# A macaron block in one stream of units, with a token-major outer residual and the output projection ahead of the probability transposes

## The chip, the cores and the metric

The kernel runs on one core of a Trainium2 chip. The metric is the time of one execution on the device in microseconds (us); of several runs the median is taken.

## What is computed

The input x holds 4 sequences of 512 tokens with 128 features. Around one attention step stand two half-weighted passes through the same network of six layers:

```python
x = x + 0.5 * ffn_net(layernorm(x))
x = x + attn(layernorm(x), w_qkv, w_o)
x = x + 0.5 * ffn_net(layernorm(x))

# ffn_net, for i in range(6): (16 heads of 64, windows of 32 tokens)
x = attn_layer(shift_tokens(x), Wqkv[i], q_scale[i], k_scale[i], Wo[i]) + x
x = ffn_layer(shift_tokens(x), ln_g[i], ln_b[i], W1[i], b1[i], W2[i], b2[i]) + x
```

`attn_layer` is local attention with normalised, rotated queries and keys: each window of 32 tokens looks at itself and the window before. `ffn_layer` is a layernorm, a product with `W1` (128 x 682), exact gelu gating and a product with `W2`. `attn` in the middle has a softmax over the axis of heads, of which there is one, so every weight is 1: each token of a sequence gets the same vector, the sum of the sequence's normalised tokens times the value weights times `w_o`.

## The kernel before

**Units and slots.** A *unit* is 128 tokens of a sequence with half of the heads. A sequence of one layer has 8 units (`UPS`) and is called a sequence-layer (`it`, 48 of them), a layer has 32, a pass through the network 192 (`UPP`). Every engine runs its own loop, written out by hand, over *slots*, one per unit; in slot n the stages of several neighbouring units are worked on. The order of the statements in the body of that loop is the order of the engine's queue. There is no planner; engines meet at semaphores.

PE's slot (L1075 and following) is: query and key projection of unit n+2 (`project_qk`, L909 to L911), query transposes of n into PSUM tile `tr0` (L936), key transposes of n into `tr1` (L949), probabilities times values of n-2 (`weigh_values`, L1010), value projection of n into `tr0` (`project_v`), scores of n (L971), then **probability transposes of n-1 into `tr1`** (`prob_major`, L984), then **output projection of n-2 into `tr0`** (`project_out`, L1025). The FFN of a sequence-layer is laid between the slots behind its last unit, by slot numbers: token-major turn at 3 (L1033), statistics at 4, feature-major turn at 6 (L1039), the six products with `W1` at 8 (`gated`, L1057 to L1059), the product with `W2` at 9 (`down`, L1068), its addition at 10 (L824). Modulo 8 the gated slot is thus slot 0 of a later sequence-layer, and the two after it are slots 1 and 2.

ACT copies PSUM to SBUF: queries (L566), keys (L571), attention outputs `ot` (L602), values `vn` (L591), transposed probabilities `pt` (L596, at the end of its slot), and takes the exponentials (L582) and squares (L548). In a gated slot, behind `pt`, it loads the gelu table (L681), computes six gates (L631) and loads the old table again (L683). DVE does row maxima, differences (L769), row sums (L776), rotations (L741, L747), the additions to the residual (L787, L824), FFN statistics (L792), the gated products `hid` (L817). POOL normalises queries and keys (L463), finishes the rotation (L436) and scales the probabilities (L442). SP issues all DMAs.

**Waits that bear on the change.** `prob_major` waits for POOL's scaled probabilities and for the key copy that frees `tr1`. `project_out` waits for `ot` and for `vn` of unit n, the copy that frees `tr0`. `pt` waits for `prob_major`. In `gated` the second product waits for `pt` (it writes `tr1`), and the fourth and later ones wait for `hid` of three products before:

```python
if i == 1:
    pe.wait_ge(pt_ready, ONE + min(n, (p + 1) * UPP))
if i >= 3:
    pe.wait_ge(hid_ready, ONE + 2 * NCH * it + i - 2)
```

**Between the passes.** The slots run per pass: `slots(p)` begins 2 slots before the pass's first unit and ends 11 behind its last, so the pipeline of engines empties and fills again. The outer residual `x0` is feature-major, [128 features, 4, 512]. Its layernorm (`macaron_ln`, L885 on PE, L718 on DVE) centres by a product with a 128 x 128 matrix, squares on ACT, averages by one-column products (L892), takes the power on POOL, spreads the result over features by products with the identity (L898) and multiplies on DVE (L716). This is done for the four sequences together: at the start behind transposes of the loaded x, after pass one for the middle attention, and again for the second pass. The middle attention itself is a reduction and a few small products (L865, L1105 to L1111, L868). At the end x0 is transposed back, copied by ACT, and written by one DMA of 1 MB (L392).

## Time and profile before

| | |
|---|---|
| median of 3 runs | 3177.44 us (3176.27 to 3177.71) |
| the profiled execution | 3177.99 us |
| its span | 3176.2 us |
| mean granted clock of PE | 0.985 |
| PE busy | 94% of the span |
| DVE, ACT, POOL busy | 85%, 78%, 79% |

The span runs from the first to the last instruction; the execution's time has 1.8 us more around it. "Busy" is time in which an engine executes, so a share says nothing of which engine the others wait for: that is read from the waits and from windows of the timeline. PEld is the loading of weights, which runs beside products.

### The profile page before, as it was taken

Reading aid. Unit: us, or ns where it says so; the run is one execution under the profiler, and the core shown is the slowest. Engines: PE = TensorE matmul, PEld = TensorE weight load, DVE = VectorE, ACT = ScalarE, POOL = GpSimd, SP = SyncE. Lnnn points to the kernel's source line nnn. Section 1 sums busy time; section 2 is a strip of 40 time slices with the busy share of each in tenths; the row PEclk is TensorE's granted clock in tenths of the full one; section 3 lists DMA queues with packets and bytes.
Section 4 is the critical chain, followed back from the end, with each engine's and each line's share of the span. In section 5 each row is a group of like instructions: output and inputs, shape, how many; then the busy total and the mean of one; then the engine's idle time right before and its main releaser. Section 6 shows DMA issues by size and latency. Waiting matters only on the chain.

```text
span 3176.2 us, 150320 instructions
## 1 busy us (share of the span) xinstructions
PE 2993.6 (94%) x63234; PEld 2516.1 (79%) x63234; DVE 2691.3 (85%) x4787; ACT 2469.2 (78%) x5064; POOL 2524.2 (79%) x2558
## 2 busy tenths in 40 slices
PE   6999999999999999999779999999999999999996
PEld 4788888878878888888657888888888788888885
DVE  4988888888899889988559888888988998898884
ACT  4888788778878887887548888887888788878885
POOL 5987888888788888887449888878887888888773
PEclk8999999999999999999889999999999999999998
DMA  2221222222222222222112222222222222222221
GB/s 85 77 64 48 77 65 54 68 70 52 68 70 57 66 67 62 65 67 54 34 28 78 61 57 71 65 52 73 69 52 67 74 52 71 61 62 53 57 52 38
DMA packets 117862, 195.44 MB, mean 62 GB/s; under 512 B 23756, under 2 KB 36552, under 8 KB 117192
## 3 DMA queue, kind: packets, MB, share of 16 engines
q1 hardware_dynamic: 117192, 185.82, 22.3%
q8 instruction: 504, 8.26, 1.1%
q14 instruction: 166, 1.36, 0.1%
HBM read 33.71 MB, written 1.05 MB: 11 GB/s over the span
## 4 chain that ended last, share of the span: by engine, by line
PE 65%; DVE 16%; issue 8%; ACT 6%; POOL 2%; DMA 0%; DVEq 0%; ACTq 0%; SPq 0%; POOLq 0%
PE of_ps L1010 8%; PE tr L1025 8%; PE s_ps L971 8%; DVE ss_floor L754 6%; PE tr L984 5%; PE tr L909 4%; PE of_ps L1068 4%; PE qk_ps L909 3%; PE qk_ps L911 3%; PE qk_ps L910 3%; PE tr L936 3%; PE tr L949 3%; PE tr L911 2%; PE tr L910 2%; DVE den L776 2%
## 5 line engine op out<-in xcount | busy, mean ns | idle before, releaser
L436 POOL TENSOR_TENSOR rotated<-rotated 128x1024 f32<-128x1024 f32 x384 | 914.9, 2383 | 22.6 <-DVE rotated L747 22.6
L463 POOL TENSOR_TENSOR rotated<-rotated,rn 128x1024 f32<-128x1024 f32 x384 | 730.8, 1903 | 30.1
L442 POOL TENSOR_TENSOR prob<-prob,rden 128x512 f32<-128x512 f32 x384 | 439.9, 1146 | 291.8 <-DVE rden L779 286.5
L548 ACT ACTIVATE sq<-qk_ps 128x1024 f32<-128x1024 f32 x384 | 393.8, 1025 | 169.7 <-PE qk_ps L911 94.1
L741 DVE TENSOR_TENSOR rotated<-qk_ps,rot 128x1024 f32<-128x1024 f32 x384 | 468.4, 1220 | 63.8 <-ACT sq L548 45.0
L747 DVE TENSOR_TENSOR rotated<-qk_ps,rot 128x512 f32<-128x512 f32 x768 | 490.9, 681 | 0.0
L754 DVE TENSOR_REDUCE ss_floor<-sq 128x16 f32<-128x1024 f32 x384 | 464.0, 1208 | 0.3
L1010 PE MATMUL of_ps<-pt,vs 64*64 64x32 f32 x12288 | 391.2, 222 | 35.3 <-DVE fstat L792 27.8
L1025 PE MATMUL tr<-ot,wo 128*128 128x128 f32 x3072 | 411.3, 277 | 1.1 <-issue 1.0
L1010 PEld LDWEIGHTS of_ps<-pt,vs 64*64 64x64 f32 x12288 | 326.0, 134 | 106.0 <-issue 49.0
L596 ACT ACTIVATE pt<-tr 128x512 f32<-128x512 f32 x384 | 229.8, 598 | 207.2 <-PE tr L984 206.7
L971 PEld LDWEIGHTS s_ps<-kt,qt 64*32 64x32 f32 x24576 | 269.2, 105 | 149.0 <-issue 148.7
L1010 PE MATMUL of_ps<-pt,vn 64*64 64x32 f32 x12288 | 383.1, 219 | 0.0
L1025 PEld LDWEIGHTS tr<-ot,wo 128*128 128x128 f32 x3072 | 375.2, 192 | 3.6 <-issue 1.9
L909 PE MATMUL qk_ps<-wqkv_hi,xs_hi 128*128 128x512 f32 x768 | 335.4, 437 | 18.1 <-DVE rotated L747 14.3
L776 DVE TENSOR_REDUCE den<-prob 128x8 f32<-128x512 f32 x384 | 260.1, 677 | 98.2 <-ACT prob L582 98.2
L971 PE MATMUL s_ps<-kt,qt 64*32 64x64 f32 x24576 | 335.5, 224 | 6.4 <-issue 5.8
L582 ACT ACTIVATE prob<-prob 128x512 f32<-128x512 f32 x384 | 243.8, 635 | 118.3 <-DVE prob L769 118.2
L1010 PEld LDWEIGHTS of_ps<-pt,vn 64*64 64x64 f32 x12288 | 328.0, 135 | 0.0
L911 PE MATMUL qk_ps<-wqkv_hi,xs_lo 128*128 128x512 f32 x768 | 305.5, 398 | 0.0
L910 PE MATMUL qk_ps<-wqkv_lo,xs_hi 128*128 128x512 f32 x768 | 304.2, 396 | 0.0
L761 DVE TENSOR_REDUCE row_max<-s_ps 128x8 f32<-128x512 f32 x384 | 263.3, 686 | 42.4 <-PE s_ps L971 34.1
(137 smaller groups left out, 6946.2 us busy)
## 6 DMA issues: line engine op xcount, KB each, us to landing
vs<-vn SPq DMA_DIRECT2D x384, 192.0 KB, 2.5
vs<-vtail SPq DMA_DIRECT2D x384, 64.0 KB, 2.0
vtail<-vn SPq DMA_DIRECT2D x384, 64.0 KB, 2.2
staging<-layer_wqkv_dram SPq DMA_DIRECT2D x72, 256.0 KB, 3.0
wo<-layer_wo_dram SPq DMA_DIRECT2D x12, 512.0 KB, 3.9
xs<-xa SPq DMA_DIRECT2D x48, 128.0 KB, 2.3
fs<-xa SPq DMA_DIRECT2D x48, 128.0 KB, 2.3
xs<-xa SPq DMA_DIRECT2D x48, 127.8 KB, 2.4
```

The source lines that it names most:

```text
L436: nc.gpsimd.tensor_tensor(rot_c[h], rot_c[h], rot_s[h], ALU.add).then_inc(rot_added, 1)
L442: nc.gpsimd.tensor_tensor(prob[h][:, :, :], prob[h][:, :, :], rden[h][:, :].unsqueeze(2).to_broadcast([P, 2 * PAIRS, KEYS]), ALU.mult).the ...
L463: nc.gpsimd.tensor_tensor(folded, folded, rn[:, :].unsqueeze(2).to_broadcast([P, 2 * UH, DH]), ALU.mult).then_inc(qkn_ready, 1)
L741: nc.vector.tensor_tensor(rot_c[h], src, part(0, 0, DH), ALU.mult)
L747: last = nc.vector.tensor_tensor(rot_s[h][:, :, :, to:to + H2], src[:, :, :, lo:lo + H2], part(1, lo, H2), ALU.mult)
L754: nc.vector.tensor_reduce(ss_floor[:, :, 0], sq[:, :, :], AX_X, ALU.add).then_inc(summed, 1)
L909: nc.tensor.matmul(dst, hi, wqkv_hi[g % 2][:, cols], start=True, stop=False)
L910: nc.tensor.matmul(dst, hi, wqkv_lo[g % 2][:, cols], start=False, stop=False)
L911: return nc.tensor.matmul(dst, lo, wqkv_hi[g % 2][:, cols], start=False, stop=True)
L971: last = nc.tensor.matmul(s_ps[c * WIN:(c + 1) * WIN, hp, (2 * a1 + gg) * KEYS:(2 * a1 + gg + 1) * KEYS], qt[h][rows, a, w * WIN:(w + 1) * ...
L1010: last = nc.tensor.matmul(o_ps[hp * DH:(hp + 1) * DH, gg, at:at + WIN], (vn if ws else vs)[h][rows, 2 * a + hp, :], pt[h][rows, 2 * hp + a ...
L1025: last = nc.tensor.matmul(tr0[:, 0:P], wo[g % 2][:, h, a, :], ot[h][:, :, a, :], start=a == 0, stop=a == PAIRS - 1)
```

## The change

It has three parts.

1. **One stream.** `slots` runs once over all 384 units. Sequence-layer 24, the first of pass two, follows 23 without a drain. What stands between the passes is done for one sequence at a time, in slots 10 to 16 behind that sequence's last layer of pass one (`mid_of`), while other sequences' units run.
2. **A token-major outer residual.** `x0` is [128 tokens, 4, 4, 128 features], as it is loaded and stored. Its layernorm takes statistics on DVE (`token_statistics`, `token_variance`), the power on POOL (`token_deviation`), normalises on DVE (`token_white`), turns by four transposes on PE (`turn`) and copies back on DVE (`token_back`). Centring and mean matrices and ACT's part of it are gone. The half-weighted addition is `half_turn` on PE and `half_sum` on DVE; the middle attention is `token_sum` and `mix` on PE with `hidden_sum` and `mixed_sum` on DVE, with `w_qkv` and `w_o` multiplied into one matrix early in the stream. `token_sum`, `mix` and the second `turn` write `tr1` and wait for `pt` of the slot. At the start x is loaded by sequence, the constants have semaphores of their own, and the low halves of the first weights are made on DVE (`first_low`) instead of POOL. The output leaves by four DMAs, one per sequence.
3. **The order in a slot.** On PE `project_out(n - 2)` stands ahead of `prob_major(n - 1)`.

The core of the diff:

```diff
+HALF_AT, STATS1_AT, SUM_AT, MIX_AT, MIXED_AT, STATS2_AT, OUT_AT, BACK2_AT = 10, 11, 12, 13, 14, 14, 15, 16
...
-        x0 = sb("x0", [P, SEQS, SEQ])
+        x0 = sb("x0", [P, SEQS, TPS, P])
...
+        slots = range(-2, UNITS + TAIL)
+        def live(u):
+            return 0 <= u < UNITS
...
+        def mid_of(n, at):
+            it = ffn_of(n, at)
+            return it - MID if it is not None and MID <= it < MID + SEQS else None
+        def half_of(n, at):
+            it = ffn_of(n, at)
+            if it is not None and it >= LAST:
+                return SEQS + it - LAST
+            return mid_of(n, at)
...
+            out_rows = out.rearrange("(n p) d -> p n d", p=P)
+            for s in range(SEQS):
+                sp.wait_ge(half_added, SEQS + s + 1)
+                sp.dma_start(out_rows[:, s * TPS:(s + 1) * TPS, :], x0[:, s, :, :]).then_inc(out_done, 16)
...
+            def token_statistics(s, k):
+                for c in range(TPS):
+                    last = nc.vector.bn_stats(xstat[:, c, :], x0[:, s, c, :])
+                last.then_inc(xstat_ready, 1)
...
+            def token_white(s, k, i):
+                dve.wait_ge(xshift_ready, k + 1)
+                if i > 0:
+                    dve.wait_ge(xturned, i)
+                for c in range(TPS):
+                    last = nc.vector.tensor_scalar(xwhite[:, c, :], x0[:, s, c, :], xrstd[k % 2][:, c:c + 1], xshift[k % 2][:, c:c + 1],
+                                                   ALU.mult, ALU.add)
+                last.then_inc(xwhite_ready, 1)
+            def token_back(s, i, src):
+                dve.wait_ge(xturned, i + 1)
+                nc.vector.tensor_scalar(xa[:, s, :], src, 1.0, None, ALU.mult).then_inc(mac_ready, 1)
+            def half_sum(j):
+                dve.wait_ge(half_ps, j + 1)
+                halves = x0[:, j % SEQS, :, :].rearrange("p (a c) d -> p a (c d)", a=2)
+                nc.vector.scalar_tensor_tensor(halves, f_ps, 0.5, halves, ALU.mult, ALU.add).then_inc(half_added, 1)
+            def hidden_sum(s):
+                dve.wait_ge(hsum_ps, s + 1)
+                nc.vector.tensor_scalar(hsum[:, :], tr1[:, 0:1], 1.0, None, ALU.mult).then_inc(hsum_ready, 1)
...
+            def mixed_sum(s):
+                dve.wait_ge(mix_ps, s + 1)
+                nc.vector.tensor_tensor(x0[:, s, :, :], tr1[:, 0:P].unsqueeze(1).to_broadcast([P, TPS, P]), x0[:, s, :, :], ALU.add
+                                        ).then_inc(mix_added, 1)
...
+            def first_low(b):
+                cols = slice(BLOCK_ORDER[b] * HALF, (BLOCK_ORDER[b] + 1) * HALF)
+                dve.wait_ge(wqkv_hi_ready, b + 1)
+                nc.vector.tensor_tensor(wqkv_lo[0][:, cols], staging[b % 2][:, :], wqkv_hi[0][:, cols].bitcast(F32), ALU.subtract
+                                        ).then_inc(wqkv_split, 1)
...
+            for s in range(2):
+                dve.wait_ge(x_in[s], 16)
+                token_statistics(s, s)
+                token_variance(s)
+            dve.wait_ge(small_set, 5)
+            first_low(0)
+            first_low(1)
+            token_white(0, 0, 0)
+            token_back(0, 0, start_ps[0])
+            dve.wait_ge(x_in[2], 16)
+            token_statistics(2, 2)
+            token_variance(2)
+            token_white(1, 1, 1)
+            token_back(1, 1, start_ps[1])
+            dve.wait_ge(x_in[3], 16)
+            token_statistics(3, 3)
+            token_variance(3)
+            first_low(2)
+            first_low(3)
+            tokens_low(0)
+            token_white(2, 2, 2)
+            token_back(2, 2, start_ps[2])
+            token_white(3, 3, 3)
+            token_back(3, 3, start_ps[3])
+            first_low(4)
+            first_low(5)
...
+            for n in slots:
+                if (s := mid_of(n, SUM_AT + 1)) is not None:
+                    hidden_sum(s)
+                if (j := half_of(n, HALF_AT + 1)) is not None:
+                    half_sum(j)
+                if (s := mid_of(n, MIXED_AT)) is not None:
+                    mixed_sum(s)
+                if (s := mid_of(n, OUT_AT)) is not None:
+                    dve.wait_ge(mix_added, s + 1)
+                    token_white(s, SEQS + 2 * s + 1, SEQS + s)
+                if (s := mid_of(n, BACK2_AT)) is not None:
+                    token_back(s, SEQS + s, tr1[:, :])
...
+                if (s := mid_of(n, STATS1_AT)) is not None:
+                    dve.wait_ge(half_added, s + 1)
+                    token_statistics(s, SEQS + 2 * s)
+                if (s := mid_of(n, STATS2_AT)) is not None:
+                    dve.wait_ge(mix_added, s + 1)
+                    token_statistics(s, SEQS + 2 * s + 1)
...
+            def turn(i, dst):
+                pe.wait_ge(xwhite_ready, i + 1)
+                for c in range(TPS):
+                    last = nc.tensor.transpose(dst[:, c * P:(c + 1) * P], xwhite[:, c, :], ident[:, :])
+                last.then_inc(xturned, 1)
+            def half_turn(j):
+                s = j % SEQS
+                pe.wait_ge(xa_ready, ONE + (MID if j < SEQS else LAST) + s + 1)
+                for c in range(TPS):
+                    last = nc.tensor.transpose(f_ps[:, c // 2, c % 2 * P:(c % 2 + 1) * P], xa[:, s, c * P:(c + 1) * P], ident[:, :])
+                last.then_inc(half_ps, 1)
+            def token_sum(n, s):
+                k = SEQS + 2 * s
+                pe.wait_ge(pt_ready, ONE + n)
+                pe.wait_ge(xshift_ready, k + 1)
+                pe.wait_ge(zeros_ready, 5)
+                for c in range(TPS):
+                    nc.tensor.matmul(tr1[:, 0:1], x0[:, s, c, :], xrstd[k % 2][:, c:c + 1], start=c == 0, stop=False)
+                for c in range(TPS):
+                    last = nc.tensor.matmul(tr1[:, 0:1], ones[:, :], xshift[k % 2][:, c:c + 1], start=False, stop=c == TPS - 1)
+                last.then_inc(hsum_ps, 1)
+            def mix(n, s):
+                pe.wait_ge(pt_ready, ONE + n)
+                pe.wait_ge(hsum_ready, s + 1)
+                pe.wait_ge(mixt_ready, 1)
+                nc.tensor.matmul(tr1[:, 0:P], hsum[:, 0:1].to_broadcast([P, P]), mixT[:, :], start=True, stop=True).then_inc(mix_ps, 1)
...
+                if (s := mid_of(U, SUM_AT + 1)) is not None:
+                    pe.wait_ge(hsum_ready, s + 1)
+                if (s := mid_of(U, MIXED_AT)) is not None:
+                    pe.wait_ge(mix_added, s + 1)
+                if (s := mid_of(U, BACK2_AT)) is not None:
+                    pe.wait_ge(mac_ready, SEQS + s + 1)
...
-                    if live(p, n - 1):
-                        prob_major(p, n - 1)
-                    if live(p, n - 2):
-                        project_out(p, n - 2)
...
+                if (it := ffn_of(n, DOWN_AT)) is not None:
+                    down(n, it)
+                if live(n - 2):
+                    project_out(n - 2)
+                if live(n - 1):
+                    prob_major(n - 1)
+                if (it := ffn_of(n, TURN_AT)) is not None:
+                    if (j := half_of(n, HALF_AT + 1)) is not None:
+                        pe.wait_ge(half_added, j + 1)
+                    token_major(it)
...
+                if (j := half_of(n, HALF_AT)) is not None:
+                    half_turn(j)
+                if (s := mid_of(n, SUM_AT)) is not None:
+                    token_sum(n, s)
+                if (s := mid_of(n, MIX_AT)) is not None:
+                    mix(n, s)
+                if (s := mid_of(n, OUT_AT)) is not None:
+                    pe.wait_ge(pt_ready, ONE + n)
+                    turn(SEQS + s, tr1[:, :])
```

**The end of a gated slot on PE, before** (`tr` stands for `tr0` and `tr1`; the last row is the first product of `gated`):

```order
L909 MATMUL tr<-wqkv_hi,xs_hi 128x512
L910 MATMUL tr<-wqkv_lo,xs_hi 128x512
L911 MATMUL tr<-wqkv_hi,xs_lo 128x512
L971 MATMUL s_ps<-kt,qt 32x64 x32
L984 MATMUL tr<-ident,prob 128x128 x4
L1025 MATMUL tr<-ot,wo 128x128 x4
L1057 MATMUL of_ps<-fn_hi,w_hi 128x256
```

The same place on PE after the change (other line numbers, the same operations):

```order
L1000 MATMUL tr<-wqkv_hi,xs_hi 128x512
L1001 MATMUL tr<-wqkv_lo,xs_hi 128x512
L1002 MATMUL tr<-wqkv_hi,xs_lo 128x512
L1072 MATMUL s_ps<-kt,qt 32x64 x32
L1132 MATMUL tr<-ot,wo 128x128 x4
L1085 MATMUL tr<-ident,prob 128x128 x4
L1164 MATMUL of_ps<-fn_hi,w_hi 128x256
```

The four products with `ot` have moved ahead of the four transposes of `prob`, directly behind the scores; this holds in every slot. ACT's order at that place is the same in both, and after the change reads (`vn` is the copy that the products with `ot` wait for, `pt` the one that waits for the transposes):

```order
L629 ACTIVATE ot<-of_ps 128x512
L618 ACTIVATE vn<-tr 128x512
L623 ACTIVATE pt<-tr 128x512
L712 ACT_TABLE_LOAD
L658 ACTIVATE gate<-of_ps,vecs 128x256
L658 ACTIVATE gate<-tr,vecs 128x256 x2
```

So the table load stands behind `pt` still, and `pt` behind transposes that now come last on PE.

**The middle on PE, before**, from the last product with `W2` of pass one:

```order
L1068 MATMUL of_ps<-hid,w 128x256 x6
L888 MATMUL tr<-x,centre_mat 128x512 x2
L888 MATMUL s_ps<-x,centre_mat 128x512 x2
L892 MATMUL tr<-mean_mat,rotated 128x1 x8
L892 MATMUL s_ps<-mean_mat,rotated 128x1 x8
L898 MATMUL tr<-ident,mac_rstd 128x128 x8
L898 MATMUL s_ps<-ident,mac_rstd 128x128 x8
L1105 MATMUL tr<-ident,wqkv_rows 128x128
L1106 MATMUL tr<-ident,wo_rows 128x128
L1109 MATMUL tr<-hsum,wvT 128x4
L1111 MATMUL of_ps<-vsum,woT 128x4
```

After the change one sequence's `token_sum` (L981, L983) at the end of its slot:

```order
L1072 MATMUL s_ps<-kt,qt 32x64 x32
L1132 MATMUL tr<-ot,wo 128x128 x4
L1085 MATMUL tr<-ident,prob 128x128 x4
L981 MATMUL tr<-xrstd,x 128x1 x4
L983 MATMUL tr<-xshift,ones 128x1 x4
L1000 MATMUL qk_ps<-wqkv_hi,xs_hi 128x512
```

The eight one-column products now stand between the transposes of one slot and the query projection of the next, in a slot that works on three other units.

## Rows read from the trace of the kernel before

**Rows 1.** The page's first part: busy time, share of the span, instructions.
```profile
PE 2993.6 (94%) x63234; PEld 2516.1 (79%) x63234; DVE 2691.3 (85%) x4787; ACT 2469.2 (78%) x5064; POOL 2524.2 (79%) x2558
```
**Rows 2.** Windows: length, then PE, PEld, DVE, ACT, POOL busy, clock, DMA; then L618.
```profile
164.50:1543.10 1378.60, 1334.89 (x28857) 1125.41 (x28852) 1217.79 (x2169) 1117.37 (x2299) 1146.94 (x1157) 1.00 0.24 63
1543.10:1748.00 204.90, 166.12 (x2815) 135.03 (x2796) 132.68 (x229) 115.22 (x236) 114.28 (x117) 0.88 0.17 44
...
L618 ACT ACTIVATE fd<-of_ps,vecs x23: 773/780/782, 164.5 to 1543.1; 128x512 f32<-128x512 f32 x23
```
**Rows 3.** PE's waits: total us, times, longest.
```profile
PE tr L909 <- ACT qt L566: 32.3, 85, 1.4
PE of_ps L1010 <- DVE fstat L792: 27.8, 46, 0.6
PE tr L984 <- POOL prob L442: 23.3, 25, 2.0
```
**Rows 4.** Timeline of a gated slot's end: start, length, engine, line; waited in brackets.
```profile
736.90 0.59 ACT L591 ACTIVATE vn<-tr 128x512 f32<-128x512 f32 x1
737.33 0.66 PE L984 MATMUL tr<-ident,prob 128*128 128x128 f32 x4
737.82 1.06 PE L1025 MATMUL tr<-ot,wo 128*128 128x128 f32 x8
738.02 0.60 ACT L596 ACTIVATE pt<-tr 128x512 f32<-128x512 f32 x1 [0.53 <-PE tr L984]
738.63 1.28 ACT L681 ACT_TABLE_LOAD   x1
739.93 0.47 ACT L631 ACTIVATE gate<-of_ps,vecs 128x256 f32<-128x256 f32 x1
740.43 0.48 DVE L817 SCALAR_TENSOR_TENSOR hid<-of_ps,vecs,gate 128x256 f32<-128x256 f32 x1 [0.92 <-ACT gate L631]
740.97 0.19 PEld L1057 LDWEIGHTS of_ps<-fn_hi,w_hi 128*128 128x128 f32 x1 [0.18 <-DVE hid L817]
```
**Rows 5.** Timeline, value copies and probability transposes of two other slots.
```profile
716.67 0.59 ACT L591 ACTIVATE vn<-tr 128x512 f32<-128x512 f32 x1
717.09 0.66 PE L984 MATMUL tr<-ident,prob 128*128 128x128 f32 x4
...
723.56 0.59 ACT L591 ACTIVATE vn<-tr 128x512 f32<-128x512 f32 x1
723.83 0.66 PE L984 MATMUL tr<-ident,prob 128*128 128x128 f32 x4
```
**Rows 6.** Timeline, DVE in the slot behind the gated one.
```profile
747.93 0.69 DVE L776 TENSOR_REDUCE den<-prob 128x8 f32<-128x512 f32 x1 [2.20 <-ACT prob L582]
```
**Rows 7.** Timeline of the start: ACT's first copy, PE's first projection.
```profile
10.63 0.31 ACT L513 ACTIVATE ident<-ident 128x128 bf16<-128x128 f32 x1 [7.74 <-DMA mask<-score_mask_dram]
...
43.32 0.47 PE L909 MATMUL qk_ps<-wqkv_hi,xs_hi 128*128 128x512 f32 x1 [1.93 <-DVE xs_lo L726]
```
**Rows 8.** Timeline, operations nearest to the new ones.
```profile
706.95 0.84 DVE L792 BATCH_NORM_STATS2 fstat<-of_ps 128x6 f32<-128x128 f32 x4
...
766.61 0.60 PE L1033 MATMUL of_ps<-ident,fs 128*128 128x128 f32 x4
...
1594.15 1.84 PE L892 MATMUL tr<-mean_mat,rotated 128*128 128x1 f32 x16
...
1598.82 0.69 DVE L716 TENSOR_TENSOR xa<-rotated,tr 128x512 f32<-128x512 f32 x1 [0.83 <-PE tr L898]
```
**Rows 9.** Timeline of the end: the last FFN addition, the output's DMA.
```profile
3166.01 0.75 DVE L824 SCALAR_TENSOR_TENSOR xa<-of_ps,vecs,xa 128x512 f32<-128x512 f32 x1 [3.02 <-PE of_ps L1068]
...
3170.67 0.42 SPq L392 DMA_DIRECT2D out<-rotated  x1
```
**Rows 10.** The page's DMA issues: KB each, us to landing.
```profile
staging<-layer_wqkv_dram SPq DMA_DIRECT2D x72, 256.0 KB, 3.0
```
**Rows 11.** Timeline, PE after a long wait as pass one drains.
```profile
1547.99 1.06 PE L984 MATMUL tr<-ident,prob 128*128 128x128 f32 x4 [1.53 <-POOL prob L442]
```

More of the change, by code:

```diff
@@ L168, in build @@
         f_ps = of_ps[:, :, HS:SEQ]
-        wide = [tr0[:, :], tr1[:, :], s_ps[:, 0, :], s_ps[:, 1, :]]
+        start_ps = [tr0[:, :], tr1[:, :], s_ps[:, 0, :], s_ps[:, 1, :]]
         gated_up = [f_ps[:, 0, :], tr1[:, 0:HS], tr0[:, 0:HS]]
@@ L243, in build @@
         xa_ready = sem("xa_ready")
[L244 to L254 removed]
+        xstat_ready = sem("xstat_ready")
@@ L277, in staged_for @@
+        def staged_for(n, at):
             it = n // UPS + 1
-            return it if live(p, n) and n % UPS == at and it < (p + 1) * SEQS * DEPTH else None
+            return it if live(n) and n % UPS == at and it < SEQ_LAYERS else None
         def block_at(m, first):
@@ new lines, in _ @@
+            token_deviation(2)
+            token_deviation(3)
+            nc.gpsimd.memset(kt[1][:, :, :], 0.0).then_inc(zeros_ready, 1)
+            for h in range(2):
+                nc.gpsimd.memset(vtail[h][:, :, :], 0.0).then_inc(zeros_ready, 1)
+            for n in slots:
+                if live(n - 1):
+                    scale_probs(n - 1)
+                if live(n + 1):
+                    inverse_norms(n + 1)
+                    normalise(n + 1)
+                if (it := ffn_of(n, STATS_AT)) is not None:
+                    inverse_deviation(it)
+                if (s := mid_of(n, STATS1_AT)) is not None:
+                    token_deviation(SEQS + 2 * s)
+                if (s := mid_of(n, STATS2_AT)) is not None:
+                    token_deviation(SEQS + 2 * s + 1)
+                g, m = layer_slot(n)
+                if m == 11:
+                    split_w1(g)
+                if g + 1 < LAYERS:
+                    if (b := block_at(m, LOW_AT)) is not None:
+                        split_low(g + 1, b)
+                    if (b := block_at(m, LOW_AT)) is not None and b < TPS:
+                        rotary_tables(g + 1, b)
+                if live(n + 2):
+                    add_rotated(n + 2)
@@ new lines, in _ @@
+            for s in range(SEQS):
+                turn(s, start_ps[s])
+            for n in slots:
+                after_gated = (it := ffn_of(n - 1, GATED_AT)) is not None
+                if after_gated and not live(n):
+                    pe.wait_ge(hid_ready, ONE + 2 * NCH * (it + 1))
+                if live(n + 2):
+                    project_qk(n + 2)
+                if live(n):
+                    query_heads(n)
+                    key_heads(n)
+                if live(n - 2):
+                    weigh_values(n - 2)
+                if live(n):
+                    project_v(n)
+                    scores(n)
+                if (it := ffn_of(n, DOWN_AT)) is not None:
+                    down(n, it)
+                if live(n - 2):
+                    project_out(n - 2)
+                if live(n - 1):
+                    prob_major(n - 1)
+                if (it := ffn_of(n, TURN_AT)) is not None:
+                    if (j := half_of(n, HALF_AT + 1)) is not None:
+                        pe.wait_ge(half_added, j + 1)
+                    token_major(it)
+                if (it := ffn_of(n, BACK_AT)) is not None:
+                    feature_major(it)
+                if (it := ffn_of(n, GATED_AT)) is not None:
+                    gated(n, it)
+                if (j := half_of(n, HALF_AT)) is not None:
[7 more added lines that the diff above has]
+                    turn(SEQS + s, tr1[:, :])
+                if n == 3:
```

558 lines of the change are left out of this document (232 added, 326 removed).

## Prediction

> **What bounds the kernel now.** I read the page's engine totals first: PE is busy 2993.6 of 3176.2 us (94%), DVE 85% [rows 1]. An average over unlike stages says little of a change that touches the start, the middle and the order inside every slot, so the windows view came second. It cuts the span at L618, which runs once per sequence-layer and shows x23 from 164.5 to 1543.1 us, so 22 intervals lie between [rows 2]. 1378.60 / 22 = 62.66 us is the steady price of a sequence-layer. PE is busy 1334.89 of that stretch (97%), at a granted clock of 1.00, the upper of its two levels, 2.4 GHz. The stretch from 1543.10 to 1748.00 holds two more intervals (one on each side of the middle) and takes 204.90 us, PE busy 166.12 only, at 0.88 [rows 2]. So the drain of pass one, the middle attention and the refill of pass two cost 204.90 - 2 x 62.66 = **79.6 us** beyond steady work.
>
> Then the waits of PE, third: in the steady stretch no single wait is large. The longest entries are the V projection behind the query copy (32.3 us in 85 waits), the value weighing behind the FFN statistics (27.8 in 46) and the probability transposes behind POOL (23.3 in 25) [rows 3]. A kernel that stands like this reacts to order: a few tenths of a us in a slot, times 47 sequence-layers, is tens of us.
>
> The timeline of one gated slot, last, shows what ends such a slot [rows 4]. Values are copied by ACT (736.90, 0.59), the probability transposes start at 737.33, the output projection at 737.82. ACT's copy of the transposes waits for them, starts at 738.02 and ends at 738.62; only then comes the gelu table load (738.63, 1.28), then gate 0 (739.93), which DVE was waiting for (0.92), then the first `hid` (740.43 to 740.91), and PE's fourth gated product had waited 0.18 for that. So the chain transposes, copy, table load, gate, hid, PE has no slack there. After it DVE starts late too: the row sums at 747.93 had waited 2.20 us for the exponentials [rows 6], and the next slots are paced by DVE. A delay of the gates is therefore on the path.
>
> **The sum, part one: the single stream.**
> - *Start.* ACT's first copy begins at 10.63 us, when the constants have landed; the first projection starts at 43.32 [rows 7]. The new start replaces centring and mean products on PE and ACT copies by DVE work. Ahead of the first token split DVE does: statistics of four sequences (0.84 each by L792's row [rows 8], and I add an estimated 0.6 each for aggregation and two small operations), two normalisations and two copies back (0.69 each by L716 [rows 8], 2.8 in all), four low halves and one token split (0.69 by the same row at least, so 3.5). That is 5.8 + 2.8 + 3.5 = 12.1, plus two waits for four transposes (0.60 each by L1033 [rows 8]) and a DMA of the tokens (about 2 of the 3.0 that a 256 KB load takes [rows 10], a part of it covered): about 16 us. 10.6 + 16 = 26.6 instead of 43.3: **-16.5** (-12 if the low halves take twice as long, -20 if half the waits are covered).
> - *Middle.* The 79.6 go, and work comes back inside slots, once for each of four sequences. PE: four transposes twice (0.60 each), the token sum (8 one-column products, 1.84 by L892's row of 16 records [rows 8]), one mixing product (1.06 / 4 = 0.27 by L1025 [rows 4]): 3.3. These three write `tr1` and so each waits for ACT's copy `pt` of the same slot, 0.60 plus its start, 0.7 each by [rows 4]: 2.1; PE's queue stands still there, the next slot's query and key projection behind it. DVE gets a half sum (0.75 by L824's row [rows 9]) and statistics (0.84 + 0.6) in the slot where it paces: 2.2. Its later pieces (mixing 0.75, second statistics 1.44, normalising and copying back 0.69 each) fall in slots paced by PE, whose work hides them, and I cost them at nothing; without that cover they are 3.6 more. Together 7.6 x 4 = 30. **-50** (-35 with no cover, -58 if all of DVE's part hides).
> - *End.* From the last FFN addition (3166.01) to the end of the span 10.2 us pass, the output's one DMA being issued at 3170.67 [rows 9], so 5.5 of them are the landing of 1 MB. After: 0.75, four transposes 0.60, a half sum 0.75, a 256 KB output about 3.0 by the load's row [rows 10], under 1 for signals: 5.9. -4.3, and about +1.8 for the other three half sums inside the last slots: **-2.5**.
> Sum of the stream: **-69** (-50 to -81).
>
> **The sum, part two: the order in each slot.**
> - *Gated slots.* With the output projection first, the transposes start later by its share of PE, 737.82 to 738.63 = 0.81 (with the ramp 0.85), and the chain above moves with them: 0.85 x 47 = **+40**. Least 0 (if gates find slack), most 0.85 + the 0.16 below.
> - *Values.* The output projection overwrites the `tr0` that the value copy reads. Before, the transposes into `tr1` covered that copy; now PE stops. In the slot at 717 us the copy ends at 716.67 + 0.59 = 717.26, the transposes had begun at 717.09: 0.17 lost. In the slot at 724 it is 724.15 - 723.83 = 0.32 [rows 5], in the gated slot 737.49 - 737.33 = 0.16 [rows 4]. The other five of eight slots lose next to nothing: there the copy is done in time, or DVE paces, or the next slot's wait for the FFN statistics (0.6 us each [rows 3]) takes it up. 0.65 x 47 = **+31**. A rule to weigh here: in the Trainium skill, "Perfetto Trace Analysis" (section on DVE and ACT instructions), a row ends before its semaphore has reached the other engines. The trace agrees: hid's row ends at 740.91 and PE's load that waited for it starts at 740.97. By that the three waits would cost 0.06 more each and the sum would be 8 us higher; I keep it inside the range.
> - *What is saved.* The 23.3 us of waits for POOL [rows 3] vanish, since the transposes come 0.8 later. Most lie in the slot two after a gated one, which DVE paces: I take **-5**, bounds 0 and -23.
> Sum of the order: **+66** (+40 to +95).
>
> Together -69 + 66 = -3 against the profiled execution's 3177.99 (span 3176.2 and 1.8 around it), which stands 0.55 above the median of the runs: 3177.44 - 3 is about **3175**. A measurement of this kernel can tell some 0.2%, 6.4 us, from no change. The two halves are worked out from separate rows, and that they cancel is chance; so each rival lets one of them fail.
>
> **Rivals.**
> 1. *The order costs nothing.* PE's waits of [rows 3] (32.3 + 27.8 us) are slack that a delay can use up, and POOL's 23.3 are gained. Then 3175 - 66 = 3109. Against it: those waits lie in slots other than 5, 6 and 0, and the gate chain has none.
> 2. *Only the gated slots pay*, the value waits being absorbed: 3175 - 26 = 3149.
> 3. *The middle is dearer (slower).* Place: the slots after a gated one in four sequence-layers, where DVE paces [rows 6]. If DVE's 2.2 + 3.6 = 5.8 us and PE's 3.3 + 2.1 = 5.4 don't overlap, and PE's key transposes, which now wait three times until DVE has read `tr1`, find DVE at another operation each time (0.69 behind 0.6, so 1.3), a sequence costs 5.8 + 5.4 + 3.9 = 15 and not 7.6, the middle 60 and not 30: 3175 + 30 = 3205. It decides from about 10 us per sequence, where the sum leaves the band of no change. Against it: DVE is busy 88% of the steady stretch (1217.79 of 1378.60 [rows 2]), so it has 7.3 us to spare per sequence-layer.
> 4. *The clock falls in every gated stage (slower).* The trace shows that PE after 1.53 us of idle ran four transposes in 1.06 us [rows 11], against 0.66 in a running stretch [rows 4]. With the change PE idles 0.18 + 0.85 = about 1.0 before the fourth gated product of every layer. If the granted clock goes from 1.00 to its lower level, 1.2 GHz, for the following 1.5 us, each layer loses 1.5: 47 x 1.5 = 70, so 3245. It decides from 0.2 us lost per layer (9 of the sum), and the granted clock of the steady stretch would show it below 1.00. Against it: 1.00 through the steady stretch [rows 2] in spite of the 85 + 46 + 25 waits of [rows 3]. This is the mechanism of which the Trainium skill speaks in "TensorE: Matmul & The Clock Gate", section "A second HAM failure mode: psum-queue depth-cycling": a PE that idles briefly and often between groups of products goes back and forth between half and full clock. By that rule the steady stretch should show it already, with those 156 waits; it shows 1.00, so the trace speaks against it here, and its chance is small.
>
> **How the numbers follow.** Forecast 0.40, no. 1 0.12, no. 2 0.18, no. 3 0.18, no. 4 0.10, anything else 0.02. The forecast's own range, from the bounds of the order and a middle stream, is 3148 to 3203. The range from 3125 to 3225 takes in the forecast, nos. 2 and 3, and leaves out nos. 1 and 4, 0.22. Faster by over 0.2% (under 3171): nos. 1 and 2 with 0.30 and 0.15 of the forecast's 0.40, 0.45. Within: 0.13 from the forecast and 0.01 from no. 3, 0.14. Slower: 0.12 from the forecast, 0.17 from no. 3, nos. 4 and else, 0.41.
>
> **What would show it.** Right: the first projection near 26 us; no stretch under clock 0.95 in the middle; steady sequence-layers of about 62.66 + 1.4 = 64.1 us; the gelu load 0.85 later behind the value copy; waits of the output projection on `vn` of some 30 us and the wait for `hid` near 1 us per layer. Wrong: 62.7 per layer (no. 1), 63.5 (no. 2), a middle of over 40 us beyond steady work (no. 3), a clock under 0.97 in the steady stretch (no. 4).

## The result, and the profile after

| | before | after the change |
|---|---|---|
| median | 3176.86 us (4 runs) | 3216.41 us (3214.03 to 3216.80, 4 runs) |
| ratio, 95% interval | 1 | 1.0123 (1.0106 to 1.0141) |
| profiled execution, its span | 3177.99, 3176.2 | 3216.80, 3215.0 |
| mean granted clock | 0.985 | 0.994 |

The change makes the kernel 39.5 us slower. I had forecast 3175, no change: the time lies in the range (3125 to 3225), the sign is that of the rivals that end slower. The sum of two large terms was wrong by 42 us, and both terms were wrong in the same direction.

The windows view of the kernel after, cut at the same operation as in [rows 2] (it is L645 now): first 19 intervals, then the seven around the middle, then 19 of pass two. The columns are those of [rows 2].

```profile
157.30:1384.90 1227.60, 1167.21 (x24936) 981.90 (x24928) 1060.69 (x1881) 952.34 (x1990) 991.20 (x1000) 1.00 0.24 62
1384.90:1881.80 496.90, 458.58 (x9302) 382.76 (x9288) 416.99 (x806) 355.05 (x735) 378.22 (x389) 0.97 0.21 56
1881.80:3107.80 1226.00, 1166.94 (x24941) 982.16 (x24932) 1059.62 (x1882) 951.14 (x1987) 986.26 (x995) 1.00 0.23 61
```

1227.60 / 19 = 64.6 us for a steady sequence-layer, where it was 62.66: **1.9 us more, at a granted clock of 1.00** as before, so the clock is not its cause. PE's busy time for 19 of them is 1167 us, 61.4 each against 1334.89 / 22 = 60.7 before [rows 2], so 1.2 of the 1.9 us is standing. The middle's seven intervals take 496.90 - 7 x 64.6 = 45 us beyond steady work, where it was 79.6 (77.6 by this cut, 516.5 - 7 x 62.7).

The same cut through the spans of five kernels (each row adds up to the span):

| us | to the first cut | 19 intervals | 7 with the middle | 19 intervals | end | span |
|---|---|---|---|---|---|---|
| before | 164.5 | 1192.0 | 516.5 | 1190.1 | 113.1 | 3176.2 |
| new order alone | 166.4 | 1228.7 | 528.8 | 1227.3 | 113.3 | 3264.5 |
| stream, old order | 155.4 | 1192.4 | 477.8 | 1191.8 | 108.5 | 3125.9 |
| the change (both) | 157.3 | 1227.7 | 496.8 | 1226.0 | 107.2 | 3215.0 |
| best version below | 153.6 | 1188.7 | 466.2 | 1187.0 | 107.8 | 3103.3 |

PE's waits in the kernel after (total us, times, longest), against [rows 3]:

```profile
PE tr L1132 <- ACT vn L618: 53.1, 173, 0.6
PE of_ps L1164 <- DVE hid L867: 29.3, 47, 0.6
...
PE qk_ps L1000 <- DVE rotated L797: 18.2, 24, 3.7
PE of_ps L1117 <- DVE fstat L842: 16.5, 47, 1.9
...
PE tr L1049 <- DVE xa L751: 3.5, 4, 0.9
...
PE tr L1085 <- POOL prob L463: 1.9, 5, 0.7
```

The first two are new and large: the output projection behind the value copy, and the gated products behind `hid`. The waits for the FFN statistics (27.8 before) and for POOL (23.3 before) have shrunk, as the work ahead of them comes later. The timeline of a gated slot after, the counterpart of [rows 4]:

```profile
745.50 0.59 ACT L618 ACTIVATE vn<-tr 128x512 f32<-128x512 f32 x1
746.23 1.13 PE L1132 MATMUL tr<-ot,wo 128*128 128x128 f32 x8 [0.25 <-ACT vn L618]
747.19 0.60 PE L1085 MATMUL tr<-ident,prob 128*128 128x128 f32 x4
747.83 0.60 ACT L623 ACTIVATE pt<-tr 128x512 f32<-128x512 f32 x1 [1.75 <-PE tr L1085]
748.45 1.28 ACT L712 ACT_TABLE_LOAD   x1
749.74 0.47 ACT L658 ACTIVATE gate<-of_ps,vecs 128x256 f32<-128x256 f32 x1
750.25 0.48 DVE L867 SCALAR_TENSOR_TENSOR hid<-of_ps,vecs,gate 128x256 f32<-128x256 f32 x1 [2.36 <-ACT gate L658]
...
750.79 0.19 PEld L1164 LDWEIGHTS of_ps<-fn_hi,w_hi 128*128 128x128 f32 x1 [0.84 <-DVE hid L867]
```

The value copy ends at 746.09, the output projection starts at 746.23, the transposes at 747.19. From the end of the value copy to gate 0 it was 739.93 - 737.49 = 2.44 us [rows 4], now 749.74 - 746.09 = 3.65: 1.21 later.

To see where in a sequence-layer the time went, I took the distance from the start of one unit's value projection to the next from the timeline, mean of the 20 sequence-layers of pass two that hold no start, middle or end, by slot modulo 8:

| us | 0 (gated) | 1 | 2 | 3 | 4 | 5 | 6 | 7 | sum |
|---|---|---|---|---|---|---|---|---|---|
| before | 10.99 | 9.41 | 7.60 | 7.74 | 6.65 | 6.71 | 7.09 | 6.50 | 62.7 |
| after | 12.21 | 9.35 | 7.64 | 7.69 | 6.70 | 6.89 | 7.37 | 6.72 | 64.6 |

All of it lies in slot 0 (+1.22) and slots 5 to 7 (+0.18, +0.28, +0.22). Slots 1 to 4 are as long as before, although PE waits for the value copy in slot 3 also: there the wait takes the place of that for the FFN statistics. Slot 7 is not among the waits of the list, as its stand is too short for it. Its copy and what follows it on PE, before and after:

```profile
730.29 0.59 ACT L591 ACTIVATE vn<-tr 128x512 f32<-128x512 f32 x1
730.83 0.66 PE L984 MATMUL tr<-ident,prob 128*128 128x128 f32 x4
...
738.65 0.59 ACT L618 ACTIVATE vn<-tr 128x512 f32<-128x512 f32 x1
739.39 1.13 PE L1132 MATMUL tr<-ot,wo 128*128 128x128 f32 x8
```

### The profile page after: what moved, and what is told of

Same layout as the page of the kernel before. It is cut to its first block, busy times and chain, and to the rows that moved or that the text cites. A ratio compares the mean times of both kernels' runs of the same rounds, so it can differ in the third digit from the quotient of the medians.

```text
span 3215.0 us, 150297 instructions
## 1 busy us (share of the span) xinstructions
PE 2993.5 (93%) x63117; PEld 2511.8 (78%) x63117; DVE 2725.2 (85%) x4934; ACT 2417.0 (75%) x5032; POOL 2522.3 (78%) x2564
## 4 chain that ended last, share of the span: by engine, by line
PE 41%; DVE 21%; ACT 20%; issue 16%; POOL 1%; ACTq 0%; DMA 0%; DVEq 0%; SPq 0%; POOLq 0%
PE tr L1132 9%; PE of_ps L1117 5%; DVE ss_floor L804 4%; DVE rotated L797 4%; PE tr L1085 4%; ACT vn L618 3%; ACT qt L589 3%; ACT sq L571 3%; PE s_ps L1072 3%; ACT kt L596 3%; ACT prob L609 3%; PE qk_ps L1000 2%; PE qk_ps L1002 2%; PE qk_ps L1001 2%; ACT pt L623 2%
## 5 line engine op out<-in xcount | busy, mean ns | idle before, releaser
L1132 PE MATMUL tr<-ot,wo 128*128 128x128 f32 x3072 | 432.9, 284 | 66.3 <-ACT vn L618 53.1
L1117 PE MATMUL of_ps<-pt,vs 64*64 64x32 f32 x12288 | 391.8, 222 | 22.3 <-DVE fstat L842 16.5
L1000 PE MATMUL qk_ps<-wqkv_hi,xs_hi 128*128 128x512 f32 x768 | 336.7, 438 | 18.2 <-DVE rotated L797 18.2
L819 DVE TENSOR_TENSOR prob<-s_ps,row_max 128x512 f32<-128x512 f32 x384 | 265.5, 691 | 13.2
```

The source lines that it names most:

```text
L1000: nc.tensor.matmul(dst, hi, wqkv_hi[g % 2][:, cols], start=True, stop=False)
L1117: last = nc.tensor.matmul(o_ps[hp * DH:(hp + 1) * DH, gg, at:at + WIN], (vn if ws else vs)[h][rows, 2 * a + hp, :], pt[h][rows, 2 * hp + a ...
L1132: last = nc.tensor.matmul(tr0[:, 0:P], wo[g % 2][:, h, a, :], ot[h][:, :, a, :], start=a == 0, stop=a == PAIRS - 1)
```

## The experiments

**1. The old order in the new stream.**

```diff
-                if live(n - 2):
-                    project_out(n - 2)
                 if live(n - 1):
                     prob_major(n - 1)
+                if live(n - 2):
+                    project_out(n - 2)
```

> The changed kernel with the old order in every slot (probability transposes ahead of the output projection), all else kept. Theory (the order costs 1.88 us per sequence-layer, the stream gains): 3216 - 48 x 1.88 = about 3126 us, steady sequence-layers of 62.7 us and slot 0 at 11.0. Rival (the single stream itself slows the steady slots, the order is harmless): about 3216, with slot 0 at 12.2 as in the changed kernel.

Measured: 3123.7 us (3122.39 to 3127.68), ratio to the kernel before 0.9831 (0.9816 to 0.9846). Slot 0 is at 10.99, the sum of a sequence-layer at 62.8. So the order costs 3216.4 - 3123.7 = 92.7 us, and the stream by itself gains 54. (In spans the two are 89 and 50: the profiled execution was the longest of the four, 3127.68 us.)

**2. The new order in the old kernel.** The same swap, in the kernel before.

> The kernel before with the new order alone (output projection ahead of the probability transposes in each slot). Theory: 3177 + 48 x 1.88 = about 3267 us, its steady sequence-layers 64.6 us. Rival (order harmless, stream to blame): 3177.

Measured: 3264.79 us, ratio 1.0272 (1.0256 to 1.0287); slot 0 at 12.23. The two halves of the change are nearly independent: 3264.8 - 3178.0 = 87 us for the order in the old kernel, 92.7 in the new.

**3 and 4. The old order in the gated slots alone, and everywhere but there** (the second run has `is None` in the first added line).

```diff
+                old_order = ffn_of(n, GATED_AT) is not None
+                if live(n - 1) and old_order:
+                    prob_major(n - 1)
                 if live(n - 2):
                     project_out(n - 2)
-                if live(n - 1):
+                if live(n - 1) and not old_order:
                     prob_major(n - 1)
```

> The changed kernel with the old order in the gated slots alone. Theory (in a gated slot the transposes hold up ACT's copy, the gelu table load and the gates, 1.23 us; the other 0.68 are waits for the value copy in slots 5 to 7): 3216 - 48 x 1.23 = about 3157 us, slot 0 back at 11.0, slots 5 to 7 unchanged at 6.89, 7.37 and 6.72. Rival (all of it is the wait for the value copy, of which a gated slot has 0.25): 3216 - 12 = 3204.

> The counterpart of the second run: the changed kernel with the new order in the gated slots alone and the old order in all others. Theory (the two costs add up): 3216 - 48 x 0.68 = about 3183 us, slot 0 at 12.2, slots 5 to 7 at 6.70, 7.1 and 6.5; its gain and that of the old order in gated slots (54.5) sum to that of the old order everywhere (92.7). Rival (the waits of slots 5 to 7 are only there because the gated slot comes late, and go with it): about 3216.

Measured: 3161.93 and 3174.86 us. One takes away 54.5, the other 41.5, 96 together against 92.7 for both: they add up. The slots agree: with the old order in gated slots slot 0 is at 10.99 and slots 5 to 7 stay at 6.89, 7.34 and 6.73; in the counterpart slot 0 stays at 12.22 and the others fall to 6.72, 7.04 and 6.50. The second came out 8 us below its expectation. Its middle took 289.0 us for four sequence-layers where the change's took 302.4, 13.4 less, of which 4 x 0.7 are the order: the rest lies in slot 4, 8.3 to 9.5 us for 10.9 to 13.6, and goes with the clock in the middle (experiment 6).

**5. The gelu table load ahead of the copy of the transposes**, new order kept.

```diff
+                if ffn_of(n, GATED_AT) is not None:
+                    nc.scalar.preload_act_table_set("gelu_and_others")
                 if live(n - 1):
                     weights_out(n - 1)
                 if (it := ffn_of(n, GATED_AT)) is not None:
-                    nc.scalar.preload_act_table_set("gelu_and_others")
                     gates(it)
```

> The changed kernel, new order kept, with ACT's gelu table load put ahead of its copy of the transposed probabilities in a gated slot. Theory (that copy holds up the load, and the load the gates): the load of 1.28 us then runs while PE projects, gate 0 starts about 1.2 us earlier, 3216 - 48 x 1.2 = about 3159 us. Rival (the gates wait for their products or for something else, not for the table): 3216.

Measured: 3172.34 us (3168.26 to 3175.49), 44 less than the change; slot 0 at 11.32. The timeline of its gated slot:

```profile
739.38 0.59 ACT L618 ACTIVATE vn<-tr 128x512 f32<-128x512 f32 x1
739.99 1.28 ACT L710 ACT_TABLE_LOAD   x1
740.12 1.13 PE L1133 MATMUL tr<-ot,wo 128*128 128x128 f32 x8 [0.26 <-ACT vn L618]
741.08 0.60 PE L1086 MATMUL tr<-ident,prob 128*128 128x128 f32 x4
741.72 0.60 ACT L623 ACTIVATE pt<-tr 128x512 f32<-128x512 f32 x1 [0.45 <-PE tr L1086]
742.37 0.19 PEld L1165 LDWEIGHTS tr<-fn_hi,w_hi 128*128 128x128 f32 x1 [0.18 <-ACT pt L623]
742.43 0.48 ACT L658 ACTIVATE gate<-of_ps,vecs 128x256 f32<-128x256 f32 x1
```

The load now runs beside PE's projection, and gate 0 starts 742.43 - 739.97 = 2.46 us behind the value copy, as in the kernel before (2.44). So the table load behind that copy was the chain. Only 0.89 of 1.22 comes back, and the same rows show most of the rest: PE still waits 0.26 us for the value copy, a wait that the new order keeps and that [rows 4] do not have. The second gated product, which writes `tr1`, now waits 0.18 for the late copy as well.

**6. Wide products in the token sum.** In the change the middle's slot 4 takes 10.9 to 13.6 us against 6.7. The timeline there, and the window behind these rows:

```profile
1498.49 1.05 PE L981 MATMUL tr<-xrstd,x 128*128 128x1 f32 x8 [0.69 <-ACT pt L623]
...
1499.41 1.03 PE L983 MATMUL tr<-xshift,ones 128*128 128x1 f32 x8
...
1502.86 1.06 PE L1030 MATMUL tr<-ident,rotated 128*128 128x128 f32 x4
```

```profile
1500.50:1504.30 3.80, 3.80 (x14) 2.97 (x13) 0.94 (x3) 1.20 (x2) 2.08 (x2) 0.55 0.00 0
```

PE stood 0.69 us, did the eight one-column products (sixteen records), and then ran at 0.55, near its lower level of 1.2 GHz: four transposes took 1.06 instead of 0.60.

```diff
-                    nc.tensor.matmul(tr1[:, 0:1], x0[:, s, c, :], xrstd[k % 2][:, c:c + 1], start=c == 0, stop=False)
+                    nc.tensor.matmul(tr1[:, 0:P], x0[:, s, c, :], xrstd[k % 2][:, c:c + 1].to_broadcast([P, P]), start=c == 0, stop=False)
...
-                    last = nc.tensor.matmul(tr1[:, 0:1], ones[:, :], xshift[k % 2][:, c:c + 1], start=False, stop=c == TPS - 1)
+                    last = nc.tensor.matmul(tr1[:, 0:P], ones[:, :], xshift[k % 2][:, c:c + 1].to_broadcast([P, P]), start=False, stop=c == TPS - 1)
```

> The changed kernel with the token sum's eight products 128 columns wide instead of one (every column the same sum). In the changed kernel the granted clock falls to 0.50 behind these products in slot 4 of the middle's sequences, and that slot takes 10.9 to 13.6 us instead of 6.7. Theory (PE's stand of 0.7 us for the copy of the transposes together with products of one column lets the clock fall): with wide products it stays at 1.00 and the slot takes about 9.7, some 12 us off the whole. Rival (the stand alone does it): the clock falls as before.

Measured: one execution, 3208.64 us; slot 4 at 9.3 to 9.7, the four sequence-layers 291.7 instead of 302.4, 10.7 less. Its window behind the sum:

```profile
1502.40:1506.20 3.80, 3.80 (x81) 3.22 (x80) 2.20 (x5) 2.25 (x5) 2.12 (x2) 1.00 0.00 0
```

1.00 with the same stand of 0.69 ahead of it, in all four sequences, so the stand alone does not do it. With the old order (experiment 1) the narrow products, with no stand ahead of them, ran on at 1.00 too, again in all four. Both together do not always do it: in experiment 5, which has both, the clock fell behind two of the four sums and stayed up behind the other two. The window behind a sum of experiment 1, then a sum of experiment 5 with the window behind it:

```profile
1461.10:1464.90 3.80, 3.80 (x80) 3.24 (x80) 2.21 (x5) 2.27 (x5) 2.33 (x2) 1.00 0.00 0
...
1555.62 1.05 PE L982 MATMUL tr<-xrstd,x 128*128 128x1 f32 x8 [0.69 <-ACT pt L623]
...
1557.60:1561.40 3.80, 3.80 (x80) 3.24 (x80) 2.21 (x5) 2.27 (x5) 1.71 (x2) 1.00 0.00 0
```

Over the runs with narrow products the clock fell behind 13 of 16 sums with the stand of 0.69 ahead (the change, experiments 3, 5 and 8) and behind none of 16 without a stand (experiments 1, 4, 9 and 10). So here it took both; what kept it up in the other three is open.

**7. The middle's first statistics a slot later.** The old order's kernel still spends 477.8 - 7 x 62.7 = 39 us on the middle. One place, in the timeline and the windows of that kernel:

```profile
1525.82 0.32 PE L1117 MATMUL of_ps<-pt,vs 64*64 64x32 f32 x8 [1.98 <-DVE fstat L842]
```

```profile
1523.80:1525.80 2.00, 0.04 (x1) 0.00 (x0) 1.93 (x9) 1.75 (x3) 2.00 (x2) 1.00 0.00 0
1525.80:1530.40 4.60, 4.58 (x136) 3.63 (x137) 3.35 (x9) 1.98 (x6) 3.85 (x6) 0.63 0.12 28
```

PE stands 2 us for the FFN statistics, which DVE does late, and the clock is at 0.63 for the 4.6 us behind. The edit sets `STATS1_AT` from 11 to 12.

> The kernel with the old order, with the middle's first token statistics on DVE moved from slot 3 to slot 4. Theory (in slot 3 they make DVE late, so that PE stands about 2 us at the value weighing of slot 4 for the FFN statistics and its clock then falls to 0.50): that wait shrinks to below 0.7, the clock at the start of slot 4 stays near 1.00, slot 3 falls from 9.1 to about 7.9; the token sum at the end of slot 4 now waits for the statistics instead. Rival (half sum and order, not the statistics, make DVE late): the wait of 2 us stays.

Measured: one execution, 3138.54 us. The waits of PE:

```profile
PE of_ps L1117 <- DVE fstat L842: 28.3, 47, 0.6
...
PE tr L981 <- issue: 12.7, 4, 3.3
```

No wait for the FFN statistics is longer than 0.6, slot 3 is back at 7.6, the clock at the start of slot 4 at 1.00: the cause is as stated. But PE now stands up to 3.3 us ahead of the token sum (the view names no releaser; its statistics are now made in the same slot), the clock falls behind that, and slot 4 takes 13 to 16 us. The kernel is slower: the work was moved, not hidden.

**8. ACT's copies ahead of its small operations**, to be rid of the wait for the value copy.

```diff
-                if live(n + 1):
-                    first_guess(n + 1)
                 if live(n - 2) and not after_gated:
                     outputs(n - 2)
                 if live(n):
                     values(n)
+                if live(n + 1):
+                    first_guess(n + 1)
```

> The changed kernel, new order kept, with ACT's output and value copies put ahead of its three small operations of the first guess in each slot (outside the slot behind a gated one), so that the value copy is done before the scores end. Theory (0.25 us in the gated slot and 0.68 in slots 5 to 7 are waits of the output projection for the value copy): these 0.93 us go, 3216 - 48 x 0.93 = about 3171 us, slots 5 to 7 at 6.7, 7.1 and 6.5. Rival (the first guess, now 1.2 us later, holds up POOL's normalisation and with it the next slot's query transposes): no gain or slower, with waits of the query transposes for POOL in the list.

Measured: 3293.38 us, ratio 1.0359 (1.0344 to 1.0375). The waits for the value copy are gone from the list, and at its head stands:

```profile
PE tr L1030 <- POOL rotated L484: 55.8, 117, 1.8
```

The rival came true, at 77 us. The run says nothing on what the value waits cost by themselves; experiments 3 and 4 do. Giving the output projection a PSUM place of its own would have shown it directly. That was not tried.

**9 and 10. A version that beats both.** From experiment 1, with the table load of experiment 5, with the middle's second normalisation on ACT (four activations with scale and bias for four DVE operations), and with the last two `turn` of the start behind the first `project_qk`.

> The kernel with the old order and three edits: gelu table load ahead of the copy of the transposed probabilities, the middle's second normalisation on ACT instead of DVE, and the start's last two turns on PE behind the first query projection. From 3123.7: the load takes away the 0.18 us that PE waited for hid, 8 us; the normalisation took 3.08 us on DVE and slot 7 9.9 instead of 6.5, four times, so about 12 us; the first projection starts at about 25 instead of 31.6, 6 us. Together about 3098. If DVE's normalisation did not set slot 7, that slot stays at 9.9; if the gates of the old order are set by their products, slot 0 stays at 11.0.

Measured: 3113.96 us, ratio 0.9791 (0.9774 to 0.9807), a gain of 10 where 25 were expected. Slot 0 gained 0.10 only (10.89), so the gates are then probably paced by their products; PE stands nowhere in that slot. The first projection starts at 24.6 us, but the first value projection came only 1.6 us sooner than in experiment 1: the rotation that it needs stands on DVE behind the rest of the start's list.

```profile
24.58 0.77 PE L1010 MATMUL qk_ps<-wqkv_hi,xs_hi 128*128 128x512 f32 x1 [4.09 <-issue]
...
32.34 1.28 DVE L784 TENSOR_TENSOR wqkv_lo<-staging,wqkv_hi 128x512 fp32r<-128x512 f32 x2
33.54 1.22 DVE L804 TENSOR_TENSOR rotated<-qk_ps,rot 128x1024 f32<-128x1024 f32 x1
```

And slot 7 stayed at 9.3 to 10.9, as ACT's normalisation now stood ahead of its copy of the transposes:

```profile
1551.17 0.66 PE L973 MATMUL tr<-ident,xwhite 128*128 128x128 f32 x4 [2.06 <-ACT pt L623]
```

So the normalisation went behind that copy, and the three PE steps of the middle into the next slot:

```diff
                 if live(n + 2):
                     project_qk(n + 2)
...
+                if (s := mid_of(n - 1, SUM_AT)) is not None:
+                    token_sum(n - 1, s)
+                if (s := mid_of(n - 1, MIX_AT)) is not None:
+                    mix(n - 1, s)
+                if (s := mid_of(n - 1, OUT_AT)) is not None:
+                    pe.wait_ge(pt_ready, ONE + n - 1)
+                    turn(SEQS + s, tr1[:, :])
                 if live(n):
                     query_heads(n)
```

> The run with the three edits once more, with the token sum, the mixing product and the second turn of the middle put behind the next slot's query projection on PE, and ACT's normalisation behind its copy of the transposes. Theory (in slot 7 PE stands for that copy, up to 2.1 us, because the normalisation comes ahead of it, and its clock then falls): slot 7 of the middle's sequences falls from 9.3 to 10.9 to about 7.1, the whole to about 3100 us. Rival (the key transposes behind the query projection then wait for DVE to read tr1 instead): no gain, 3114.

Measured: **3104.83 us** (3102.60 to 3108.53), ratio to the kernel before 0.9771 (0.9756 to 0.9786). Slot 7 is at 8.4 to 8.6, not 7.1, as PE still stands for the normalisation:

```profile
1546.16 0.63 PE L973 MATMUL tr<-ident,xwhite 128*128 128x128 f32 x4 [0.76 <-ACT xwhite L638]
```

## Why the prediction was wrong

**For the order the mechanism was right, and the rival with a clock that falls in gated stages was not it.** The steady stretch ran at 1.00 with 1.9 us more per sequence-layer. The order costs in the two places named, slot 0 by the chain from transposes to gates, and slots 5 and up by the value copy; the experiments show both and that they add up. What failed there are sizes:

- *Gated slots: +0.85, with 0.16 for the value copy 1.01; measured 1.22.* I took the output projection's share from [rows 4], 0.81, where it runs on behind other products. Behind a wait it is 747.19 - 746.23 = 0.96. And between the end of the copy's row and PE's start 0.14 us pass, 746.09 to 746.23, which I left out. 0.16 + 0.14 + 0.96, less 0.06 since the transposes now take 0.60 and not 0.66, is 1.20.
- *Values in the other slots: 0.17 + 0.32 and nothing in slot 7; measured 0.18 + 0.28 and 0.22.* I subtracted the start of the transposes from the end of the copy. But PE does not start when the copy's row ends: it is 0.14 later in the gated slot, and 739.39 - 739.24 = 0.15 in slot 7. I had put this way at 0.06 from one row (`hid` to a weight load) and left it out of the sum. It is what the Trainium skill says in "Perfetto Trace Analysis", section on DVE and ACT instructions: the row ends before the semaphore has arrived. The trace agrees, with 0.14. In slot 7 the copy had ended 0.05 behind the transposes' start (730.88 and 730.83); with the 0.15 that is 0.20 of the 0.22. That slots 5 and 6 came out near the forecast is luck: 0.32 was a high row, the mean in slot 6 over 40 sequence-layers is 0.17, as in slot 5. With 0.14 more in each, 0.62 would have been due, and 0.46 arrived.
- *POOL's waits: -5; measured nothing.* They went from 23.3 to 1.9 us, and slot 2 stayed at 7.6: a wait for DVE's rotation took their place (18.2 us in 24 waits, 14.3 in 4 before).

So the order came to +89 us (the spans of experiment 1 and the change) and not +66: (0.21 + 0.19) x 47 = 19, and the 5 that were not saved. That is inside its stated bounds of 40 to 95, but its terms at their highest, 1.50 x 47 with nothing saved and the 8 us of the semaphore's way, add up to 79 only.

**The stream gained 50 us, not 69** (spans of the kernel before and of experiment 1):
- *Start: -16.5 forecast, -9.1 measured.* The first projection started at 31.61, not 26.6. I had counted DVE's work and not PE's queue: all four `turn` stand ahead of the first projection there, the third behind a normalisation of 3.20 us where 0.69 was priced (last section). But this is not what cost the gain. With two of the turns moved the first projection starts at 24.6 (experiment 9), sooner than forecast, and the first cut comes only 0.4 us earlier than in experiment 1 (155.1 for 155.4; 153.6 in experiment 10). The step that failed is that the start ends with the first projection: DVE's list goes on, and the rotation of the first queries and keys waits until 33.5 for it.
- *Middle: -50 forecast, -38.7 measured.* The 30 us put back are 39, with the new order 45. The step that failed is that DVE's later pieces fall in slots paced by PE and cost nothing. The normalisation, 0.69 by its nearest row, took 3.08 us (last section); behind it the row sums and POOL's scaling came late, PE stood 1.83 us at the probability transposes and 0.88 for the copying back (rows below), and slot 7 took 9.9 us instead of 6.5. And the additional work of DVE in slot 3 made PE stand 2 us at the value weighing, after which the clock fell (experiment 7). That is the kind of the third rival, the dearer middle, at a third to a half of its size, and with 45 us its sign (over 40) was met; the sign of a right forecast, no stretch under clock 0.95 in the middle, was missed (0.55). Its mechanism shows in part: PE's key transposes wait for DVE's reading of `tr1` once per sequence (L1049, 0.9 us), not three times, and most of the time lies in slots 3, 4, 5 and 7, not right behind the gated slot.
- *End: -2.5 forecast, -4.6 measured.* The output's DMA is issued at 3212.28, 2.22 behind the last addition, not 2.1, and it lands sooner than I had reckoned.

Slot 7 of one of the four sequences in experiment 1, the chain of the second point:

```profile
1621.56 3.08 DVE L744 TENSOR_SCALAR xwhite<-x,xrstd,xshift 128x128 f32<-128x128 f32 x4
1624.55 0.68 DVE L826 TENSOR_REDUCE den<-prob 128x8 f32<-128x512 f32 x1
1625.55 1.04 POOL L463 TENSOR_TENSOR prob<-prob,rden 128x512 f32<-128x512 f32 x1 [1.77 <-DVE rden L829]
1626.65 0.66 PE L1085 MATMUL tr<-ident,prob 128*128 128x128 f32 x4 [1.83 <-POOL prob L463]
...
1631.38 0.63 PE L1049 MATMUL tr<-ident,rotated 128*128 128x128 f32 x4 [0.88 <-DVE xa L751]
```

The two steady stretches of experiment 1 are 2 us longer than before, which makes up the 50. Both misses were too favourable, 23 us in the order and 19 in the stream. Since I had made the forecast of two terms that nearly cancel, an error of a third in either decided the sign. The wide range was right for that; a likeliest value in its middle was not.

## What to carry to other kernels

Ahead of a chain that leads over an engine switch (here a copy, a table load, gates), the producer that feeds the chain goes first, and work that nobody waits for goes behind it; swapping two neighbours on PE cost 2.7% in one kernel and 3.0% in the other. A step that writes a buffer just being read should stand behind another step that covers the read. And where a change has parts that pull apart, time each part by itself: the stream alone was worth 1.7%, and in the whole it did not show.

## What was not expected of the hardware

A DVE operation can stand for the length of a POOL instruction. The timeline of the change: the third of the start's normalisations, beside POOL's memset; the last of them, with POOL idle, and the first projection; then POOL at the middle's normalisation, and that normalisation (four operations, the first of them shown apart).

```profile
24.67 3.20 DVE L744 TENSOR_SCALAR xwhite<-x,xrstd,xshift 128x128 f32<-128x128 f32 x4
24.75 1.91 POOL L515 MEMSET kt<- 128x2176 f32 x1
...
29.68 1.10 DVE L744 TENSOR_SCALAR xwhite<-x,xrstd,xshift 128x128 f32<-128x128 f32 x4
31.61 0.78 PE L1000 MATMUL qk_ps<-wqkv_hi,xs_hi 128*128 128x512 f32 x1
...
1518.84 2.37 POOL L457 TENSOR_TENSOR rotated<-rotated 128x1024 f32<-128x1024 f32 x1
...
1518.98 2.31 DVE L744 TENSOR_SCALAR xwhite<-x,xrstd,xshift 128x128 f32<-128x128 f32 x1
1518.98 3.08 DVE L744 TENSOR_SCALAR xwhite<-x,xrstd,xshift 128x128 f32<-128x128 f32 x4
```

Four operations take 1.10 us beside an idle POOL, and 3.08 when POOL has begun a 2.37 us instruction just before: the first of them lasts 2.31 and ends within 0.1 us of POOL's. The Trainium skill has this in "GPSIMD Engine Reference", section "Specifications": POOL's SBUF interfaces are shared with VectorE, and operations of VectorE in a two-port mode, or with two inputs in SBUF, contend with it. The trace agrees that the two contend, in all four sequences (3.08 each); in which mode the operation ran no row shows. POOL is busy 78% of this kernel, so such an operation on DVE should be priced with POOL's instruction in front of it.
